# Attention passes of a graph network: values projected two graphs ahead and behind y, the next group's h rounded before the first graph's third exponentials

## What was changed

The v of graphs 2 and 3 leave `start_attention`; each step t = 0 to 5 now projects v of graph t + 2, where steps 0 to 3 projected that of graph t + 4. In a step y is projected before v. ScalarE rounds the second group's h ahead of the third exponentials of graph 0, and VectorE splits it ahead of two of graph 1's biases. In a step VectorE splits the heads before it adds the first bias, and keeps v as the last thing of the softmax. The number of instructions stays the same.

```diff
-            begin = ([("v", 0, 0), ("v", 1, 0), ("v", 2, 0), ("h", 1, 2), ("v", 3, 0)]
-                     + [("q", 1, m) for m in range(CHUNKS)])
+            begin = [("v", 0, 0), ("v", 1, 0), ("h", 1, 2)] + [("q", 1, m) for m in range(CHUNKS)]
             steps = []
             for t in range(GRAPHS):
                 steps += [("t", t, m) for m in range(CHUNKS)]
-                if t + 4 < GRAPHS:
-                    steps.append(("v", t + 4, 0))
+                if t + 2 < GRAPHS:
+                    steps.append(("v", t + 2, 0))
...
# TensorE, start_attention
                 scores(a0 + 1)
-                project_v(a0 + 2)
                 for c in range(CHUNKS):
                     transpose_h(n, c)
-                project_v(a0 + 3)
                 for m in range(CHUNKS):
                     project_q(n, m)
...
# TensorE, attention_step
                     transpose_probs(a, 2)
-                    if t + 4 < GRAPHS:
-                        project_v(a + 4)
+                    if t > 0:
+                        project_out(a - 1)
+                    project_v(a + 2)
                     if t == 1:
                         project_k(n, 1)
-                    if t > 0:
-                        project_out(a - 1)
                     weigh_values(a, 0)
...
# ScalarE, start_attention
                 exponentials(a0, 1)
-                exponentials(a0, 2)
                 for c in range(CHUNKS):
                     round_hT(n, c)
+                exponentials(a0, 2)
                 exponentials(a0 + 1, 0)
+                keep_q(n, 0)
                 exponentials(a0 + 1, 1)
-                keep_q(n, 0)
+                keep_q(n, 1)
                 exponentials(a0 + 1, 2)
-                keep_q(n, 1)
                 keep_q(n, 2)
...
# VectorE, start_attention
                 find_abs(a0 + 1, 0)
-                add_bias(a0 + 1, 1)
-                add_bias(a0 + 1, 2)
-                keep_v(a0 + 2)
-                find_abs(a0 + 1, 1)
                 for c in range(CHUNKS):
                     split_hT(n, c)
-                keep_v(a0 + 3)
+                add_bias(a0 + 1, 1)
+                find_abs(a0 + 1, 1)
+                add_bias(a0 + 1, 2)
                 invert_sums(a0)
...
# VectorE, attention_step
-                    add_bias(a + 2, 0)
                     if t > 0:
                         split_headsT(a - 1)
+                    add_bias(a + 2, 0)
                     keep_probsT(a, 1)
...
                     find_abs(a + 2, 1)
-                    if t + 4 < GRAPHS:
-                        keep_v(a + 4)
                     add_bias(a + 2, 2)
                     find_abs(a + 2, 2)
+                    keep_v(a + 2)
```

## What the kernel has to compute

```python
def attention(h, adj, Wq, Wk, Wv, bv, Wo, bo, times):       # first: times = 2, fourth: times = 1
    q, k, v = h @ Wq.T, h @ Wk.T, h @ Wv.T + bv              # 128 x 384, 12 heads of 32
    a = einsum('bnhd,bmhd->bhnm', q, k) * 384 ** -0.5 + times * adj[:, None]
    a = where(all(a == 0, axis=-1), -inf, a)
    p = nan_to_num(softmax(a, axis=-1))
    return einsum('bhnm,bmhd->bnhd', p, v) @ Wo.T + bo
h = maximum(layernorm(x), 0); x = x + attention(h, ...)      # and so on for each layer
```

## Where the time went without the edit

| | before |
|---|---|
| median of the runs | 384.07 us |
| profiled execution, time of its own | 383.63 us |
| its span on the slowest core | 381.4 us (379.8 to 381.4 over the cores) |
| granted TensorE clock, mean of a core | 0.996 to 1.000 |
| PE busy | 345.0 us, 90% |
| DVE busy | 267.9 us, 70% |
| ACT busy | 218.3 us, 57% |
| POOL busy | 175.7 us, 46% |
| PE on the chain of work that ended last | 74% |
| DVE, ACT, POOL on that chain | 13%, 6%, 2% |
| start of the first attention, its last step's weighing | 29.3 us, about 109 us |
| start of the second attention, end | 298 us, 381.4 us |

### Its profile

One profiled execution on the slowest core, in us unless ns is written; L12 is line 12 of the kernel. 1 busy time (PEld: TensorE's weight loads), 2 busy tenths in 40 slices (PEclk: granted clock), 3 DMA queues, 4 the chain that ended last, 5 costly groups with the idle time before them and its releaser, 6 DMA issues.

```text
span 381.4 us, 7604 instructions; the slowest of 8 cores (379.8 to 381.4 us)
## 1 busy us (share of the span) xinstructions
PE 345.0 (90%) x2496; PEld 296.4 (78%) x2496; DVE 267.9 (70%) x1074; ACT 218.3 (57%) x722; POOL 175.7 (46%) x250
## 2 busy tenths in 40 slices
PE   2798898887899999999999999999999799888976
PEld 1577677776678899899899899899978587777755
DVE  3828666779877887677667667778725684758894
ACT  3444777799653454545664433656532487848781
POOL 3140366396742547554545433566502127416552
PEclk9999999999999999999999999999999989999999
DMA  7921009212000033030023030012001000000101
GB/s 185 271 90 49 0 2 162 67 64 65 2 0 2 1 65 103 2 125 0 2 73 94 0 125 1 1 27 79 2 0 64 1 2 1 2 23 21 42 25 62
DMA packets 13078, 18.11 MB, mean 47 GB/s; under 512 B 880, under 2 KB 13040, under 8 KB 13040
## 3 DMA queue, kind: packets, MB, share of 16 engines
q1 hardware_dynamic: 12896, 17.44, 16.8%
q10 hardware_dynamic: 144, 0.20, 0.1%
HBM read 16.06 MB, written 1.57 MB: 46 GB/s over the span
## 4 chain that ended last, share of the span: by engine, by line
PE 74%; DVE 13%; ACT 6%; issue 2%; DMA 2%; POOL 2%; SPq 0%; POOLq 0%; DVEq 0%
PE bank L338 18%; PE bank L340 17%; PE bank L339 17%; PE bank L586 5%; DVE probs L1063 5%; PE bank L601 4%; PE bank L599 4%; DVE row_abs L1073 3%; PE bank L472 3%; ACT probs L714 2%; ACT probsT L723 2%; PE bank L486 2%; DMA weights<-weight 2%; PE bank L577 2%; PE bank L451 1%
## 5 line engine op out<-in xcount | busy, mean ns | idle before, releaser
L338 PE MATMUL bank<-weights_high,odd_high 128*128 128x384 f32 x240 | 91.9, 383 | 6.5 <-ACT probsT L723 6.5
L714 ACT ACTIVATE probs<-probs,neg_row_max 128x128 f32<-128x128 f32 x192 | 74.6, 398 | 10.5 <-DVE row_abs L1073 10.4
L339 PE MATMUL bank<-weights_low,odd_high 128*128 128x384 f32 x240 | 80.5, 335 | 0.0
L930 POOL TENSOR_TENSOR probs<-probs,inv_kept 128x512 f32<-128x512 f32 x44 | 45.6, 1063 | 68.1 <-DVE inv_kept L1081 68.1
L340 PE MATMUL bank<-weights_high,odd_high 128*128 128x384 f32 x216 | 72.6, 336 | 0.0
L338 PEld LDWEIGHTS bank<-weights_high,odd_high 128*128 128x128 f32 x240 | 45.3, 189 | 11.6 <-ACT probsT L723 8.4
L1063 DVE CUSTOM_DVE_ANT_0 probs<-adj,bank 128x128 f32<-128x128 f32 x192 | 43.4, 283 | 15.0 <-PE bank L451 14.7
L339 PEld LDWEIGHTS bank<-weights_low,odd_high 128*128 128x128 f32 x240 | 45.3, 189 | 3.0
L340 PEld LDWEIGHTS bank<-weights_high,odd_high 128*128 128x128 f32 x216 | 40.5, 188 | 0.0
L1183 DVE TENSOR_TENSOR qT<-bank,vectors 128x384 f32<-128x384 f32 x48 | 26.6, 555 | 18.1 <-PE bank L340 18.0
L714 ACT ACTIVATION_READ_ACCUMULATOR probs<-probs,neg_row_max 128x1 f32 x192 | 37.6, 196 | 0.0
(11 more groups left out here) (107 smaller groups left out, 827.6 us busy)
## 6 DMA issues: line engine op xcount, KB each, us to landing
weights<-weight SPq DMA_DIRECT2D x17, 576.0 KB, 5.3
vectors<-vector SPq DMA_DIRECT2D x19, 192.0 KB, 7.8
x<-x_in SPq DMA_DIRECT2D x8, 192.0 KB, 8.0
y_out<-x SPq DMA_DIRECT2D x8, 192.0 KB, 1.9
adj<-adj_in SPq DMA_DIRECT2D x2, 256.0 KB, 8.9
consts<-consts_in ACTq DMA_DIRECT2D x1, 192.0 KB, 3.7
```

The costliest lines, as they stand in the source:

```text
L338: pe.matmul(to, left_high, right_high, start=c == 0, stop=False)
L339: pe.matmul(to, left_high, right_low, start=False, stop=False)
L714: ins = act.activation(probs[:, a % 2, h], probs[:, a % 2, h], ACT.Exp, scale=-1.0, bias=neg_row_max[:, a % 2, h:h + 1], accum_out=row_sum ...
L930: pool.tensor_tensor(probs[:, a % 2, at], probs[:, a % 2, at], inv_kept[:, a % 2, at].unsqueeze(2).to_broadcast([128, PER_CHUNK, NODES]), ...
```

## On the chip

New time over old: 0.9752, so faster.

| | before | after |
|---|---|---|
| median of the runs | 384.06 us | 374.75 us |
| ratio after / before, 95% interval | | 0.9752 [0.9739, 0.9766] |
| span of the profiled execution | 381.4 us | 372.7 us |
| PE busy | 345.0 us, 90% | 344.3 us, 92% |
| first pass, first scores to the last transposes of graph 7 | 77.3 us | 72.0 us |

The kernel became 2.5% faster: 9.3 us by the medians, 9.5 us by the ratio, which leaves out one slow run of each kernel (400.37 and 406.82 us, with cores at a lower clock). The forecast was 378.6 us, with a range that ended at 375.5. The profiled executions differ by 8.7 us: 5.3 in the first attention pass, 3.3 in the second, and nothing in the convolutions.

The account below looks back on a forecast made before the run. TensorE bounds both attention passes' first steps; in steps 4 and 5 softmax on ScalarE and VectorE keeps pace or holds it back. Gains of 3.5 us (first pass) and 2.0 us (second) give 384.07 - 5.5 = 378.6 us, range 375.5 to 382.5.

Parts of the forecast that it names:

- Only idle time can be gained, as the products moved cancel: Both attention passes: two v products, 2.9 us, leave each start and return in steps 4 and 5, so only PE idle counts.
- The start of the first pass, 0.4 us: First pass start: the 1.3 us wait for a kept v goes, but q waits longer for split h; gain 0.4 us.
- Steps 0 to 3: First pass: y fills v's 3.2 us wait for copied probabilities, but busy ScalarE leaves little room; gain 1.2 us.
- y would wait for its heads: First pass, steps 0 to 3: y, filling v's wait, itself waits for the rounded and split heads; no separate size given.
- Steps 4 and 5 of the first pass: Early head split and 1.4 us more for softmax gain 0.9 of 1.7 us for heads, 1.0 of 1.2 for last bias.
- The second pass, 2.0 us: Second pass: equally long probabilities wait, fewer weights for ScalarE to round, no wait for the last bias; gain 2.0 us.
- The way to a slower time: Late-kept v and bias behind the split delay each softmax; PE waits some 1 us more in each of twelve steps: 396 us.

## Afterwards

### Why the time fell more than predicted

**The main cause.** TensorE waited in steps 1 to 3 of both attention passes for a bank of PSUM that ScalarE had yet to copy (1.2, 0.7 and 1.2 us, with 0.2 in step 0: 3.2 us a pass). ScalarE copies it behind four exponentials, but rounds the heads that y needs ahead of them. The change puts the products of y, 1.7 us of them, into that wait, and VectorE splits the heads ahead of the first bias so that they are ready. With v put back ahead of y and all else of the change kept, the kernel took 384.7 us, ratio 1.0029: the whole gain hangs on that order. It isn't enough alone: y ahead of v (with v kept last) gave 2.5 us in the old kernel, 4.1 with the early split, 7.0 with h rounded and split early besides, and 9.5 with v spread. So the parts depend on each other: spreading v over steps 0 to 5 was worth 2.5 us behind y, while with v ahead of y all the other parts together gave nothing, since a v in six steps meets that wait six times (5.6 us a pass against 3.2).

**Only idle time can be gained, as the products moved cancel.** Right: PE is busy 345.0 us before and 344.3 after. The products of one v were taken as 1.4 us of PE; from the first to the next thing behind them they take 1.7 us, which matters little to a sum in which they cancel.

**The start of the first pass, 0.4 us.** Right in size: the products of two v, 1.7 us each, left it and it is 3.8 us shorter. The wait of 1.3 us for a kept v went, and that for the split h grew from 0.6 to 1.5 us. The forecast gave no price to the early rounding, on which this rests. In the kernel with v four graphs ahead it shortened the first start by 2.0 us (19.30 to 17.33), and taking out the products of two v then by 1.9 us, not 3.4, since they had covered the wait for the split h. With the old order in the changed kernel the start is 4.7 us longer, and the kernel took 382.3 us.

**Steps 0 to 3: since ScalarE is busy 7.53 of 7.8 us, little room is left, 1.2 of the 3.2 us.** This is the step that failed. The mechanism was named (y fills the wait), but the term was too small: steps 1 to 3 gave 3.1 us in the first pass, against the 1.2, and 3.7 in the second. In these steps y waited 0.3 us for its heads in the first pass and not at all in the second. Nor was ScalarE full in the second pass, as step 3 of that pass shows in the kernel before (length, then busy us of PE, PEld, DVE, ACT, POOL):

```profile
345.70:353.60 7.90, 6.74 (x83) 5.75 (x78) 6.39 (x33) 6.55 (x28) 4.47 (x6) 1.00 0.07 25
```

In the first pass ScalarE's busy time in one window isn't the work of one step. In steps 1 to 3 it was busy 22.4 us before (88 instructions) and 20.9 after (79), with the same list to work through: most of the rest moved on into steps 4 and 5, where it had time (12.5 us and 52 instructions before, 13.9 us and 59 after, in steps that are now 1.7 us longer together). It did hold y back where it had no time left: in step 3 of the first pass it is busy all 7.09 us and rounds the heads (at 71.37 us) behind exponentials left over from step 2, so y waits 0.3 us for them; the same step of the second pass, with no weight to round in it, is 6.48 us.

**y would wait for its heads.** It did, by 1.2 us in the first pass over steps 3 to 5, and in the same steps of the second pass not at all. With the bias put back ahead of the split it waits 2.9 us in each pass, and the kernel took 379.9 us.

**Steps 4 and 5 of the first pass: 0.9 us for the heads and 1.0 for the last bias.** Nearly right: steps 4 to 6 gave 1.7 us (the products of two v came in, 3.4 us, and the steps grew by 1.7). In steps 4 and 5 the wait for heads fell from 1.7 to 0.9 us, and that for the last bias from 1.2 to 0.4. The products of v are what shortens the latter: with v put back four graphs ahead and all else kept it is 1.9 us.

**The second pass, 2.0 us.** Measured 3.3, as the sum of three terms, one of which the forecast didn't have. Steps 1 to 3 gave 3.7 us and steps 4 to 6 2.4 us (a wait of 1.1 us for heads went, that for GpSimd's probabilities fell from 2.3 to 0.5, and one of 0.9 us for a kept v came), but the start lost about 2.8 us: it shed the products of two v, 3.4 us, and became only 0.6 us shorter. Without these products PE waits 0.8 us for the last normalised graph, which they had covered, and 1.0 instead of 0.6 us for the split h, and its clock stays down longer. Granted clock is the third number from the right: one window of the kernel before, then two of the kernel after.

```profile
304.40:308.00 3.60, 3.58 (x32) 3.47 (x33) 3.56 (x17) 2.21 (x11) 1.00 (x3) 0.62 0.00 0
```

```profile
302.00:305.00 3.00, 2.01 (x8) 1.44 (x7) 1.92 (x5) 3.00 (x12) 0.00 (x0) 0.50 0.00 0
305.00:308.00 3.00, 3.00 (x9) 2.32 (x8) 2.93 (x21) 2.18 (x12) 0.09 (x1) 0.50 0.02 5
```

0.50 is 1.2 of 2.4 GHz. As an estimate from all windows of the start, (1 - clock) / 0.5 times the length gives about 3.4 us at half clock before and 6.8 after. With v four graphs ahead and the rest kept, the second start takes 20.0 us with the products of two v in it, at a mean clock of 0.91 (0.92 before), against 19.8 us without them at 0.83, and the whole pass 72.0 us against 72.1: there the two placements of v are even. That this loss comes from their leaving is shown by that run; how it divides between idle time and clock is read from the traces alone.

**The way to a slower time**, v kept last holding up the next transposes: it is there, a wait of 0.2 us in the first pass and 0.9 us in the second, at step 6 alone. It takes 1.1 us of the gain, not the 12 us that was feared, and in no other step does PE wait for a kept v.

### What to carry to other kernels

When an engine waits in front of a product for a buffer, look for other work that is ready at that moment, by reading in which order the releasing engine serves its customers: here y's input came before the exponentials and v's buffer behind them. Judge the room on the releasing engine over several steps and not by one window, since its work may lag into a step that has time, and not by one pass, since the other may give it less to do. An order like this is a set: test the parts both added one by one and taken away one by one, for y ahead of v was worth 2.5 us as the first part and 10.6 us as the last.

### What the runs showed of the hardware that was not expected

A longer wait of TensorE cost more than its own length, through the clock. In the first start of the changed kernel a wait of 1.5 us (and one of 1.05 us that ended 2.4 us before it began) left the granted clock at 1.00:

```profile
34.45:38.30 3.85, 2.41 (x36) 2.05 (x36) 3.81 (x14) 3.27 (x12) 0.00 (x0) 1.00 0.01 2
38.30:44.59 6.29, 6.25 (x28) 5.13 (x29) 4.34 (x22) 6.29 (x31) 2.33 (x3) 1.00 0.00 0
```

With h rounded and split late, a wait of 3.7 us at the same place brought it to 0.50, and the q products, 6.25 us at full clock, took 8.7: 2.2 us more of wait cost 2.5 us besides. In the second start 1.2 us more of the same wait made the start 1.9 us longer. The Trainium skill, "TensorE: Matmul & The Clock Gate", Part 1, says that a gate passes the full or half of the array's clock by how busy the engine has been of late; the traces agree, with 0.50 in windows that follow idle time and 1.00 in the busy steps.
